# A bf16 map load split in two transfers, so that parts used once are loaded once

## The chip, the cores and the metric

One Trainium2 chip, one of its cores. The metric is the time of one execution on the device, in microseconds, as the median of several runs; lower is better. Engines are named as in the profile: PE (matmul), PEld (its weight load), DVE (vector), ACT (scalar), POOL (GpSimd), SP (the sync engine, which here only issues DMA transfers).

## The reference

The input x is 16 images of 64 channels, 256 x 256. Two layers follow one another:

```
x = x + spectral_conv(group_norm(x)) # 32 x 17 low frequencies, 4 heads of 16 channels
x = x + lorentz_norm(group_norm(x))
```

The second layer treats the 64 channels of a pixel as a point on a hyperboloid:

```
alpha = max(<x, mu>, 1 + eps);  d = arccosh(alpha)
coef  = d / sqrt(alpha^2 - 1)
v     = coef * (x - alpha * mu)
s     = gamma * v' / (sqrt(mean d^2) + eps) + beta # v' : v moved back to the origin
out   = [sqrt(1 + |s|^2), s]
```

What matters here: for each pixel there are two numbers, coef and one called beta in the kernel (made of alpha, mu and channel 0). With them each channel of the output is a product of per-channel numbers and per-pixel numbers, plus x.

## The kernel before

It has three stages with DRAM tensors between them. Stage A (to about 860 us) takes statistics and the low frequencies of x. Stage B (to about 1790 us) works out the per-pixel maps, an image at a time. Stage C (from about 1808 us to the end) makes the output. An image is 16 tiles in stage C (`T`); a tile is 128 partitions of 2048 numbers (`TC`), that is 1 MB. A partition is half a channel, so 64 channels x 2 halves (`s`) give 128.

**The maps.** PE multiplies in bf16 where it spreads the maps over the channels. To keep float32's accuracy, a map is cut into three bf16 parts, high, middle and low, and so is each per-channel factor; six of the nine products are summed: high x (high, middle, low), middle x (high, middle), low x high. So for each map the high part is needed three times, the middle part twice and the low part once, as rows of the moving matrix. Stage B writes eight rows for each pixel to DRAM (`maps`, 8 rows x 2 halves = 16), where the high part already stands twice (line 922 copies it). Stage C loads each of the 16 rows twice, into 32 of the 128 partitions of the tile `c_rt`, every fourth from partition 2. Unused partitions hold zeros, and `MAP_ROWS` says which row meets which part of the factor; its table goes to `misc` before the launch, and stage B builds the weights `keep_lw` from it. Partitions 0 to 63 hold coef's rows, 64 to 127 beta's.

**A tile of stage C**, in two halves of 1024 numbers: PE multiplies the spectral part (line 1175, `c_p_u`), DVE adds x (L1297), PE multiplies maps and factors (line 1187, `c_p_f` and `c_p_p`), DVE multiplies by x (L1307) and writes into the output buffer, ACT takes squares (L1259) and moves `c_p_p` (L1252), POOL adds the two (L1349), and PE sums the squares of all channels (L1201). Channel 0 of an image is made afterwards, in the next image's first tile (DVE lines 1315 to 1319).

**The queue of SP.** All loads and stores of stage C are issued by SP in an order written out by hand. For tile t it issues, each once its own wait is over: the maps of tile t + 2 (L1098), two small loads of the float32 beta map into rows of `keep_mv` (L1100, tensor `bmap`), x of tile t + 2 (L1090), the store of tile t - 2 (L1106). At tiles 5 and 9 it also loads the next image's modes, at tile 7 the dense maps, and at tile 5 it stores channel 0. There are four buffers each of `c_rt`, `keep_mv`, x and the output (`NB`). DVE's L1307 waits until the store that last read its output buffer has landed. The three map transfers of a tile share a semaphore, on which PE waits before the tile (48 = 3 x 16).

Of the kernel before, what the change touches and what calls it, by code (L numbers as in the profile page):

```python
# [20 lines left out]
ALU = mybir.AluOpType  # L21
# [10 lines left out]
G = C // 2  # L32
GN_EPS = 1e-5
EPS = 1e-5
MAP_AT, MAP_STEP = 2, 4
MAP_ROWS = (((0, 0), (1, 0), (3, 0)), ((0, 1), (1, 1)), ((2, 0),))


def constants():

    import numpy as np
    kx, ky = np.arange(KX), np.arange(KY)
    c = {}
    rows = np.arange(H).reshape(128, 2)
    th = 2 * np.pi * rows[:, :, None] * kx / H
    c["dft_h"] = np.concatenate([np.cos(th), -np.sin(th)], 2)
    cols = np.arange(W).reshape(2, 128).T
    tw = 2 * np.pi * cols[:, :, None] * ky / W
    t = np.zeros((128, 2, 2, M2))
    t[:, 0, :, :KY], t[:, 0, :, KY:M2] = np.cos(tw), -np.sin(tw)  # L50
    t[:, 1, :, :KY], t[:, 1, :, KY:M2] = np.sin(tw), np.cos(tw)
    c["dft_w"] = t
    p = np.arange(128)
    same = (p[:, None] // KX == p[None] // KX).astype(float)
    dc = same * (p[:, None] % KX == 0)
    c["sel"] = np.stack([np.ones((128, 128)), dc, same, np.repeat(p[:, None] % KX == 0, 128, 1),
                         np.repeat(p[:, None] == 0, 128, 1)], 1)
    e = np.full((128, 2, KY), 2.0)
    e[:, :, 0] = 0.5
    x = np.full((128, 2, KY), 2.0)  # L60
    x[:, :, 0] = 1.0
    e[p % KX == 0, :, 0] = 0.0
    x[p % KX == 0, :, 0] = 0.0
    c["mode_w"] = np.stack([e, 2 * x], 1)
    hh = 2 * np.pi * kx[:, None] * np.arange(H) / H
    ih = np.zeros((64, H))
    ih[:KX], ih[KX:2 * KX] = np.cos(hh), np.sin(hh)
    c["idft_d"] = ih.reshape(64, 2, 16, 4, 2).transpose(0, 4, 3, 1, 2).reshape(64, H)
    ih[KX] = np.arange(H) >= H // 2
    c["idft_c"] = ih.reshape(64, 2, 2, 16, 2, 2).transpose(0, 2, 4, 3, 5, 1).reshape(64, H)  # L70
    w = 2 * np.pi * ky[:, None] * np.arange(W) / W
    scale = np.where(ky == 0, 1.0, 2.0)[:, None] / N
    iw = np.zeros((64, W))
    iw[:KY], iw[KY:M2] = scale * np.cos(w), -scale * np.sin(w)
    iw[KY] = 0.0
    iw[M2 + 2] = 1.0
    c["idft_w"] = np.tile(iw, (1, 4))
    m = np.zeros((128, 24))
    m[:, 0:4] = p[:, None] // KX == np.arange(4)
    m[:, 4] = np.where(p % KX == 0, -float(N), 0.0)  # L80
    m[:, 5] = np.where(p % KX == 0, 0.0, -1.0)
    m[:, 6] = -m[:, 5]
    for s in range(2):
        m[:, 8 + s] = p % 2 == s
    m[:, 10] = np.where(p // 2 == 0, 1.0, -1.0)
    for a, at in enumerate((12, 18)):
        for part, rows in enumerate(MAP_ROWS):
            for slot, again in rows:
                for s in range(2):
                    m[MAP_AT + MAP_STEP * (16 * a + 4 * slot + 2 * s + again), at + 2 * part + s] = 1.0  # L90
    c["misc"] = m
    return {k: np.ascontiguousarray(v, dtype=np.float32) for k, v in c.items()}

# [498 lines left out]
TC = 2048  # L592
# [19 lines left out]
def stage_b(nc, ctx, io, B, keep):  # L612
    x, spec, stats, bias, cst = io["x"], io["spec"], io["stats"], io["bias"], io["cst"]
    sem = lambda n: ctx.enter_context(nc.semaphore("b_" + n))
    NX, T = 4, HALF // TB
# [4 lines left out]
    maps_v = io["maps"].rearrange("b (q s) (k j n) -> b j (s k) q n", s=2, j=4, n=512)  # L620
# [8 lines left out]
    e_ready, maps_ready, maps_out, beta_out, dmap_out = sem("e_ready"), sem("maps_ready"), sem("maps_out"), sem("beta_out"), sem("dmap_out")  # L629
# [5 lines left out]
    with ExitStack() as mem:  # L635
# [22 lines left out]
        x0d, al, t1, t2, w1, w2, dist, beta = (dn[:, k] for k in range(8))  # L658
        dmap = sb("dmap", [128, 3, 512])
        coef, lmap, x10 = (dmap[:, k] for k in range(3))  # L660
        junk = sb("junk", [128, 512], BF16)
        maps = sb("maps", [128, 8, 512], BF16)
# [200 lines left out]
        def _(dve):  # L863
            V = nc.vector
            ch = Chain(dve, chain)
# [20 lines left out]
            def dense(b, par):  # L886
                dve.wait_ge(x0_in, b * 64 + 64)
                dve.wait_ge(y_mm, b + 1)
                dve.wait_ge(al_mm, b * T + T)
                if not is_at(b, 0):  # L890
                    dve.wait_ge(dmap_out, b * 16)
                    dve.wait_ge(beta_out, b * 64)
                    dve.wait_ge(maps_out, b * 64)
                V.tensor_scalar(al[:], p_al[par][:], col(ac, b), 1.0 + EPS, ALU.add, ALU.max).then_inc(al_read, 1)
                V.scalar_tensor_tensor(out=x10[:], in0=x0d[:], scalar=brow[:, 0:1], in1=p_y[par][:], op0=ALU.add, op1=ALU.add).then_inc(x10_ready, 1)
                dve.wait_ge(al_read, b + 1)
                V.tensor_tensor(t1[:], al[:], al[:], ALU.mult).then_inc(squares_ready, 1)
                ch.step(V.tensor_scalar(t2[:], al[:], 1.0, None, ALU.subtract))
                V.scalar_tensor_tensor(out=t2[:], in0=al[:], scalar=1.0, in1=t2[:], op0=ALU.add, op1=ALU.mult).then_inc(squares_ready, 1)
                dve.wait_ge(x10_ready, b + 1)  # L900
                ch.step(V.tensor_scalar(coef[:], x10[:], col(q2, b), col(q3, b), ALU.mult, ALU.add))
                ch.step(V.scalar_tensor_tensor(out=beta[:], in0=al[:], scalar=s1(5), in1=coef[:], op0=ALU.mult, op1=ALU.add))
                V.scalar_tensor_tensor(out=lmap[:], in0=beta[:], scalar=s1(7), in1=p_ls[par][:], op0=ALU.mult, op1=ALU.add).then_inc(ls_read, 1)
                dve.wait_ge(ls_read, b + 1)
                ch.inc(V.tensor_scalar(lmap[:], lmap[:], col(lc, b), None, ALU.add))
                dve.wait_ge(roots, b * 2 + 2)
                V.tensor_tensor(t1[:], al[:], w2[:], ALU.add).then_inc(e_ready, 1)
                ch.step(V.reciprocal(t2[:], w1[:]))
                dve.wait_ge(logs, b + 1)
                ch.step(V.tensor_tensor(coef[:], dist[:], t2[:], ALU.mult))  # L910
                both = ((coef, 0, w1), (beta, 4, w2))

                for v, k, r in both:
                    ch.inc(V.tensor_copy(maps[:, k], v[:]))
                ch.wait()
                for v, k, r in both:
                    ch.inc(V.tensor_tensor(r[:], v[:], maps[:, k], ALU.subtract))
                ch.wait()
                for v, k, r in both:
                    ch.inc(V.tensor_copy(maps[:, k + 1], r[:]))  # L920
                ch.wait()
                ch.inc(V.tensor_copy(maps[:, 2::4], maps[:, 0::4]))
                ch.inc(V.tensor_tensor(maps[:, 3], w1[:], maps[:, 1], ALU.subtract))
                V.tensor_tensor(maps[:, 7], w2[:], maps[:, 5], ALU.subtract).then_inc(maps_ready, 1)
                ch.wait()
                dve.wait_ge(maps_ready, b + 1)

# [114 lines left out]
def stage_c(nc, ctx, io, B, keep):  # L1042
    x, spec, cst, out = io["x"], io["spec"], io["cst"], io["out"]
    sem = lambda n: ctx.enter_context(nc.semaphore("c_" + n))
    T = HALF // TC
    CH = T // 2
    GR = 2 * T
    NB = 4
# [15 lines left out]
    with ExitStack() as mem:  # L1064
# [20 lines left out]
        def _(sp):  # L1085
# [6 lines left out]
            def load_maps(b, t):  # L1092
                if not (is_at(b, 0) and t < NB):
                    sp.wait_ge(f_mm, b * GR + 2 * (t - NB) + 2)
                if t >= T:
                    b, t = b + 1, t - T
                r, m = rt[t % NB], mv[t % NB]
                sp.dma_start(r[MAP_AT::MAP_STEP], maps_v[b, t].unsqueeze(1).to_broadcast((16, 2, TC))).then_inc(r_in[t % NB], 16)  # L1098
                for at in range(2):
                    sp.dma_start(m[64 * at + M2:64 * at + M2 + 2].rearrange("p (n r) -> p n r", n=2), bmap_v[b, t, at]).then_inc(r_in[t % NB], 16)  # L1100

# [54 lines left out]
        def _(pe):  # L1156
# [7 lines left out]
            def first_layer(b, t, n):  # L1164
                g = b * GR + 2 * t + n
                if n == 0:
                    pe.wait_ge(r_in[t % NB], b * (48 * T // NB) + 48 * (t // NB) + 48)
                    if t % CH == 0:
                        pe.wait_ge(z_sb, b * 16 + 8 * (t // CH) + 8)
                if not (is_at(b, 0) and t == 0 and n == 0):  # L1170
                    pe.wait_ge(u_done, g)
                for r in range(2):
                    for at in range(2):
                        i = 4 * (t % CH) + 2 * n + r
                        last = nc.tensor.matmul(p_u[:, 512 * at + W * r:512 * at + W * r + W], zc[t // CH][64 * at:64 * at + 64, i],  # L1175
                                                mv[t % NB][64 * at:64 * at + 64, W * (2 * n + r):W * (2 * n + r) + W], start=True, stop=True)
                last.then_inc(u_mm, 1)
# [258 lines left out]
```

## Time and profile before

| | |
|---|---|
| median of 3 runs | 3402.9 us (3400.07 to 3404.29) |
| the profiled execution | 3402.9 us, span 3401.3 us |
| busy: PE, DVE, ACT, POOL | 2764.8, 2643.2, 2170.1, 1539.6 us |
| DMA | 1211.86 MB, 356 GB/s over the span |
| stage C | 256 tiles from about 1808 us on |

The span is from the first to the last instruction of the profiled execution; what lies around it is 1.6 us. An engine's busy time is the sum of its instructions; DMA's share is the mean over the core's 16 DMA engines, and it can stand a little above 1, since packets of one engine overlap.

### The profile page before, as it was taken

The page shows a single profiled execution, that of the slowest core. Times are in us where ns is not written, and L with a number is a line of the kernel's source. Part 1 is how long each engine was busy: PE and PEld are TensorE (multiplying, and loading weights), DVE is VectorE, ACT ScalarE, POOL GpSimd, SP SyncE. Part 2 cuts the span into 40 slices and gives each one's busy share as a digit, 9 for nine tenths or more (in the row PEclk, how much of TensorE's full clock was granted, in tenths as well). Part 3 has the DMA queues.
Part 4 walks back from the last instruction along what each step waited for, and adds up shares of the span by engine and source line. Part 5 has one row for each costly group of instructions (what it writes and reads, how often), then busy time and mean ns, then how long its engine had stood idle before and what let it go on. Part 6 is the DMA issues. An engine that isn't in the chain of part 4 may idle for free. (4 is left out here: it accounts for less than half of the span.)

```text
span 3401.3 us, 69785 instructions
## 1 busy us (share of the span) xinstructions
PE 2764.8 (81%) x26146; PEld 1268.5 (37%) x26146; DVE 2643.2 (78%) x2515; ACT 2170.1 (64%) x3122; POOL 1539.6 (45%) x927
## 2 busy tenths in 40 slices
PE   5999999999167777777657998888888888888887
PEld 2444444444012122122114444444444444444443
DVE  0699999999977565564546988888888888888888
ACT  5999999999001110110116887787777787787777
POOL 0012112112112111111215877777777787777778
PEclk9999999999578899889988999999999999999999
DMA  9999999999179999999995999999999999999999
GB/s 377 339 336 338 341 336 340 339 340 342 59 268 374 380 382 401 380 385 404 375 365 224 385 398 395 387 371 374 377 375 384 385 382 368 371 382 375 389 376 350
DMA packets 275913, 1211.86 MB, mean 356 GB/s; under 512 B 30257, under 2 KB 30966, under 8 KB 193398
## 3 DMA queue, kind: packets, MB, share of 16 engines
q1 hardware_dynamic: 256982, 1151.62, 90.1%
q0 software_dynamic: 18720, 57.30, 4.7%
q8 instruction: 148, 2.42, 0.3%
q14 instruction: 63, 0.52, 0.0%
HBM read 892.79 MB, written 315.93 MB: 355 GB/s over the span
## 5 line engine op out<-in xcount | busy, mean ns | idle before, releaser
L1349 POOL TENSOR_TENSOR keep_x<-keep_x,c_pp 128x1024 f32<-128x1024 f32 x512 | 1215.8, 2376 | 363.3 <-DVE keep_x L1307 362.2
L1297 DVE SCALAR_TENSOR_TENSOR keep_x<-keep_x,keep_k,c_p_u 128x1024 f32<-128x1024 f32 x512 | 653.4, 1276 | 122.7 <-PE c_p_u L1175 94.9
L1307 DVE SCALAR_TENSOR_TENSOR keep_x<-c_p_f,keep_k,keep_x 128x1024 f32<-128x1024 f32 x512 | 657.0, 1283 | 116.1 <-DMA out<-keep_x 67.2
L1252 ACT ACTIVATE c_pp<-c_p_p,keep_cols 128x1024 f32<-128x1024 f32 x512 | 571.2, 1116 | 259.0 <-PE c_p_p L1187 258.1
L1175 PE MATMUL c_p_u<-keep_mv,c_zc 64*128 64x256 f32 x4096 | 591.2, 408 | 75.7 <-DVE keep_x L1297 73.8
L1259 ACT ACTIVATE c_sq<-keep_x,keep_cols 128x1024 f32<-128x1024 f32 x512 | 584.8, 1142 | 61.3 <-DVE keep_x L1297 61.2
L247 PE MATMUL a_p_rows<-keep_x,a_dft_h 128*64 128x512 f32 x2048 | 491.0, 604 | 100.0 <-ACT a_rows L354 68.0
L347 ACT ACTIVATE a_junk<-keep_x 128x1024 bf16<-128x1024 f32 x512 | 543.8, 1062 | 26.9 <-DMA keep_x<-in_x 19.6
L1175 PEld LDWEIGHTS c_p_u<-keep_mv,c_zc 64*128 64x128 f32 x4096 | 359.2, 189 | 356.4 <-issue 215.1
L720 PE MATMUL b_p_al<-keep_x,b_awc 128*32 128x512 f32 x2048 | 308.1, 676 | 220.0 <-DMA keep_x<-in_x 191.8
L1187 PE MATMUL c_p_f<-c_rt,keep_lw 64*128 64x512 bf16 x1024 | 312.4, 385 | 114.1 <-DVE keep_x L1307 102.7
L424 DVE TENSOR_TENSOR a_prod<-a_wm,a_xh 128x2176 f32<-128x2176 f32 x128 | 310.3, 2424 | 8.3 <-DVE a_xh L500 4.9
L1187 PE MATMUL c_p_p<-c_rt,keep_lw 64*128 64x512 bf16 x1024 | 315.6, 389 | 0.0
L427 DVE TENSOR_REDUCE a_y<-a_prod 128x68 f32<-128x2176 f32 x128 | 309.8, 2421 | 5.6
L773 ACT ACTIVATE b_zs<-b_p_z 34x512 f32<-34x512 f32 x16 | 9.4, 589 | 464.1 <-PE b_p_zl L731 464.1
L720 PE MATMUL b_p_ls<-keep_x,b_awc 128*32 128x512 f32 x2048 | 299.5, 659 | 0.0
L1201 PE MATMUL c_p_t<-c_sq,c_hw 128*32 128x512 f32 x2048 | 286.6, 633 | 1.3 <-ACT c_sq L1259 1.3
L559 POOL DMA_DIRECT2D spec<-a_y x16 | 9.4, 588 | 598.6 <-DVE a_yrot L435 598.6
L1161 PEld LDWEIGHTS c_p_z<-keep_idft,keep_ys 128*37 128x37 f32 x7936 | 231.7, 114 | 105.2 <-issue 105.2
L1161 PE MATMUL c_p_z<-keep_idft,keep_ys 128*37 128x64 f32 x7936 | 270.8, 221 | 0.0
L247 PEld LDWEIGHTS a_p_rows<-keep_x,a_dft_h 128*64 128x64 f32 x2048 | 131.5, 137 | 360.0 <-ACT a_rows L354 175.5
L876 DVE TENSOR_REDUCE b_vm<-b_prod 64x34 f32<-64x2176 f32 x16 | 67.8, 4238 | 194.9 <-PE b_p_zl L731 194.7
(212 smaller groups left out, 2796.4 us busy)
## 6 DMA issues: line engine op xcount, KB each, us to landing
keep_x<-in_x SPq DMA_DIRECT2D x512, 1024.0 KB, 10.6
keep_x<-in_x SPq DMA_DIRECT2D x128, 2048.0 KB, 20.3
out<-keep_x SPq DMA_DIRECT2D x256, 1024.0 KB, 16.5
c_rt<-maps SPq DMA_DIRECT2D x256, 128.0 KB
maps<-b_maps POOLq DMA_DIRECT2D x64, 256.0 KB, 13.3
dmap<-b_dmap POOLq DMA_DIRECT2D x16, 768.0 KB, 25.1
c_dmap<-dmap SPq DMA_DIRECT2D x16, 768.0 KB, 16.4
b_spt<-spec POOLq DMA_DIRECT2D x32, 296.0 KB, 13.3
```

Source lines behind the costliest of these rows:

```text
L247: last = nc.tensor.matmul(p_rows[i][64 * t:64 * t + 64, :], dft_h[:, j], xt[q % NX][:, t::2, i, j * W:(j + 1) * W], start=(j == 0), stop=( ...
L347: nc.scalar.activation(junk[h % 2][:].rearrange("p (i w) -> p i w", i=2), xt[q % NX][:, h], ACT.Square, accum_out=sq[:, q, h:h + 1]).then_ ...
L424: ch.step(V.tensor_tensor(prod[:].rearrange("p o a n -> p (o a) n"), wm[:, 2 * q:2 * q + 2].rearrange("p o a n -> p (o a) n"), over, ALU.m ...
L720: last = nc.tensor.matmul(out[32 * j:32 * j + 32, :], awc[:, par, kind, 15 - k:47 - k], xt[t % NX][:, at:at + 512], start=(k == 0), stop=F ...
L1161: last = nc.tensor.matmul(p_z[64 * at:64 * at + YS, 64 * c:64 * c + 64], ys[:, 8 * part + c], idft[:, chunk, at], start=True, stop=True)
L1175: last = nc.tensor.matmul(p_u[:, 512 * at + W * r:512 * at + W * r + W], zc[t // CH][64 * at:64 * at + 64, i], mv[t % NB][64 * at:64 * at ...
L1187: last = nc.tensor.matmul(p[:, 512 * k:512 * k + 512], keep["lw"][at:at + 64, b].rearrange("p c s -> p (c s)"), rt[t % NB][at:at + 64, c:c ...
L1252: S.activation(pp[n][:], p_p[:], ACT.Identity, bias=keep["cols"][:, b, 1:2]).then_inc(pp_done, 1)
L1259: S.activation(sq[t % 2][:, 1024 * n:1024 * n + 1024], xt[t % NB][:, 1024 * n:1024 * n + 1024], ACT.Square, scale=keep["cols"][:, b, 0:1]) ...
L1297: V.scalar_tensor_tensor(out=u, in0=u, scalar=kc, in1=p_u[:], op0=ALU.mult, op1=ALU.add).then_inc(u_done, 1)
L1307: V.scalar_tensor_tensor(out=ot[t % NB][:, at], in0=p_f[:], scalar=kinv, in1=xt[t % NB][:, at], op0=ALU.add, op1=ALU.mult).then_inc(f_done, 1)
L1349: P.tensor_tensor(o, o, pp[n][:], ALU.add).then_inc(o_done, 1)
```

## The change

Rows of `maps` are reordered so that the four parts of which two copies in `c_rt` are used (high and middle, of both maps) come first and the four that are used once (a second high, low) come last. Stage C loads the first eight rows (4 parts x 2 halves) twice each, into every eighth partition from 2, and the last eight rows once, into every sixteenth partition from 6. So `c_rt` gets 24 rows in place of 32, by two transfers in place of one. The table of rows follows, and PE waits for four transfers a tile in place of three. Stage B still writes eight rows a map tile; its copy of the high parts has other strides.

```
-MAP_AT, MAP_STEP = 2, 4
-MAP_ROWS = (((0, 0), (1, 0), (3, 0)), ((0, 1), (1, 1)), ((2, 0),))
+TWICE_AT, ONCE_AT = 2, 6
+MAP_ROWS = (((0, 0), (0, 1), (1, 1)), ((2, 0), (2, 1)), ((1, 0),))
...
-            for slot, again in rows:
+            for kind, n in rows:
                 for s in range(2):
-                    m[MAP_AT + MAP_STEP * (16 * a + 4 * slot + 2 * s + again), at + 2 * part + s] = 1.0
+                    row = ONCE_AT + 16 * (4 * a + 2 * n + s) if kind == 1 else TWICE_AT + 8 * (2 * (4 * a + 2 * n + s) + kind // 2)
+                    m[row, at + 2 * part + s] = 1.0
...
-                both = ((coef, 0, w1), (beta, 4, w2))
+                both = ((coef, 0, w1), (beta, 2, w2))
...
-                ch.inc(V.tensor_copy(maps[:, 2::4], maps[:, 0::4]))
-                ch.inc(V.tensor_tensor(maps[:, 3], w1[:], maps[:, 1], ALU.subtract))
-                V.tensor_tensor(maps[:, 7], w2[:], maps[:, 5], ALU.subtract).then_inc(maps_ready, 1)
+                ch.inc(V.tensor_copy(maps[:, 4::2], maps[:, 0:4:2]))
+                ch.inc(V.tensor_tensor(maps[:, 5], w1[:], maps[:, 1], ALU.subtract))
+                V.tensor_tensor(maps[:, 7], w2[:], maps[:, 3], ALU.subtract).then_inc(maps_ready, 1)
...
-                sp.dma_start(r[MAP_AT::MAP_STEP], maps_v[b, t].unsqueeze(1).to_broadcast((16, 2, TC))).then_inc(r_in[t % NB], 16)
+                sp.dma_start(r[TWICE_AT::8], maps_v[b, t, 0:8].unsqueeze(1).to_broadcast((8, 2, TC))).then_inc(r_in[t % NB], 16)
+                sp.dma_start(r[ONCE_AT::16], maps_v[b, t, 8:16]).then_inc(r_in[t % NB], 16)
...
-                    pe.wait_ge(r_in[t % NB], b * (48 * T // NB) + 48 * (t // NB) + 48)
+                    pe.wait_ge(r_in[t % NB], b * (64 * T // NB) + 64 * (t // NB) + 64)
```

## Rows read from the trace of the kernel before

**Rows 1.** The page: busy us (share of the span), then tenths in 40 slices.

```profile
PE 2764.8 (81%) x26146; PEld 1268.5 (37%) x26146; DVE 2643.2 (78%) x2515; ACT 2170.1 (64%) x3122; POOL 1539.6 (45%) x927
...
DMA  9999999999179999999995999999999999999999
```

**Rows 2.** The chain of waits, 1820 to 3401 us: shares by line.

```profile
by line: DMA out<-keep_x 34.8%; DVE keep_x L1307 13.2%; DVE keep_x L1297 11.9%; PE c_p_u L1175 11.3%; PE c_p_t L1201 7.9%; PE c_p_f L1187 5.8%; POOL keep_x L1349 4.5%; issue 3.4%; DVE c_arg L1317 2.2%; PE c_p_z L1161 2.2%; DVE c_arg L1318 0
```

**Rows 3.** The timeline of SP, stores alone: start us, us, engine line operation.

```profile
1825.12 0.37 SPq L1106 DMA_DIRECT2D out<-keep_x  x1
...
1913.61 0.37 SPq L1106 DMA_DIRECT2D out<-keep_x  x1
...
2704.99 0.37 SPq L1106 DMA_DIRECT2D out<-keep_x  x1
...
2721.54 0.37 SPq L1106 DMA_DIRECT2D out<-keep_x  x1
...
2727.07 0.37 SPq L1106 DMA_DIRECT2D out<-keep_x  x1
...
2781.95 0.37 SPq L1106 DMA_DIRECT2D out<-keep_x  x1
...
2804.94 0.37 SPq L1106 DMA_DIRECT2D out<-keep_x  x1
...
3304.64 0.37 SPq L1106 DMA_DIRECT2D out<-keep_x  x1
```

**Rows 4.** The waits, 1913.61 to 3304.64 us: total us, times, longest us.

```profile
DVE keep_x L1307 <- DMA out<-keep_x: 67.2, 102, 1.6
...
DVE keep_x L1297 <- DMA keep_x<-in_x: 23.2, 32, 1.5
PEld c_p_u L1175 <- DMA keep_mv<-bmap: 13.8, 16, 1.1
```

**Rows 5.** The windows: length, busy us of PE, PEld, DVE, ACT, POOL, clock, DMA share, GB/s.

```profile
2704.99:2804.94 99.95, 86.90 (x1024) 43.92 (x1024) 84.70 (x69) 78.80 (x81) 77.19 (x33) 0.98 1.00 380
2706.00:2745.00 39.00, 35.31 (x400) 17.63 (x404) 34.25 (x29) 31.62 (x34) 30.42 (x14) 0.96 0.98 361
2745.00:2805.00 60.00, 51.59 (x628) 26.29 (x620) 49.54 (x40) 47.18 (x48) 46.77 (x20) 1.00 1.02 392
```

**Rows 6.** The chain of waits, 2745 to 2805 us: start us, us, what.

```profile
2749.22 19.50 DMA out<-keep_x
```

**Rows 7.** The timeline of SP, 1820 to 1826 us.

```profile
1820.77 0.54 SPq L1098 DMA_DIRECT2D c_rt<-maps  x1
1821.35 0.74 SPq L1100 DMA_DIRECT2D keep_mv<-bmap  x2
```

**Rows 8.** DMA, 1820.7 to 1823.68 us: packets, then share of 16 engines.

```profile
DMA packets 60, 0.15 MB, mean 50 GB/s; under 512 B 20, under 2 KB 20, under 8 KB 60
...
q1 hardware_dynamic: 60, 0.15, 14.9%
```

**Rows 9.** DMA, 2783.3 to 2806.2 us: packets and issues, KB each, us to landing.

```profile
DMA packets 1424, 9.23 MB, mean 403 GB/s; under 512 B 210, under 2 KB 210, under 8 KB 372
...
keep_x<-in_x SPq DMA_DIRECT2D x4, 1024.0 KB, 16.0
out<-keep_x SPq DMA_DIRECT2D x4, 1024.0 KB, 16.4
c_rt<-maps SPq DMA_DIRECT2D x4, 128.0 KB
keep_mv<-bmap SPq DMA_DIRECT2D x8, 8.0 KB
```

**Rows 10.** Groups of instructions, 200 to 1790 us: busy us, mean ns, idle before.

```profile
L922 DVE COPY b_maps<-b_maps 128x1024 bf16<-128x1024 bf16 x16 | 6.8, 427 | 0.5
```

**Rows 11.** The waits of SP, 2745 to 2805 us: total us, times, longest us.

```profile
SPq L1106 <- POOL keep_x L1349: 16.6, 10, 2.1
SPq L1098 <- PE c_p_p L1187: 12.0, 9, 2.8
```

## The prediction

> **What bounds the kernel now.** I started at the busy shares and the 40 slices [rows 1]. No engine is busy all the time: PE 81%, DVE 78% of the span. The row to notice is the DMA one, whose slices stand at nine tenths or more nearly throughout. The change lives in the third stage (from about 1808 us), so I read the chain of waits of that stage next [rows 2]. It gives 34.8% to the stores of the output, 25.1% to DVE's two operations and 27.2% to PE's four kinds of matmul. So the chain changes hands between DMA and compute.
>
> When does it change hands? The issue times of the stores show it [rows 3]. Image 0 (1825.12 to 1913.61) takes 88.5 us, 5.53 us a tile. A middle image (2704.99 to 2804.94) takes 99.95 us: two tiles in 16.55 us at its start, where DVE also makes channel 0; then tiles at the compute pace (2721.54 to 2727.07 is 5.53); and at the end tiles of 5.75 us (2781.95 to 2804.94 is four tiles in 22.99). The 14 middle images take 1391.03 us (1913.61 to 3304.64), 99.4 us each. The waits over these 14 [rows 4] say what the difference is: DVE waits 67.2 us for stores that free an output buffer and 23.2 us for loads, PE 13.8 us for the bmap load, 104 us or 7.4 us an image. Without them an image would take about 92 us, image 0's 88.5 plus DVE's pause. There is no such DMA wait in image 0.
>
> The windows [rows 5] tell whether DMA gets a rest in the part of the image where compute sets the pace. It hardly does: the DMA share is 1.02 in the last 60 us, 0.98 in the 39 us before, and 1.00 over the image (packets overlap a little, so about 1.02 is full). So the transfers are late everywhere; in the first part the lateness is only stored up in the four-deep buffers, and the last tiles pay for it. A store of that part takes 19.5 us to land and release DVE [rows 6], while four tiles of compute last 22 us.
>
> **Which DMA engine sets that pace.** A transfer is finished when the slowest engine that has a part of it is finished, so how a small transfer is dealt matters. One moment shows it cleanly, the first map loads of the stage, when the queue was empty. SP issued a map load (128 KB) and two bmap loads (8 KB each) [rows 7], and they make 60 packets [rows 8]. Of these, 20 are under 512 B and 40 are larger, and 0.15 MB fits 32 rows of 4 KB and 8 of 2 KB. The 20 small ones are the completion words, one for each engine that took part: 16 for the map load and 2 for each bmap load. The steady part agrees [rows 9]: 4 loads, 4 stores, 4 map loads and 8 bmap loads give 12 x 16 + 8 x 2 = 208, and 210 are counted; 16 words each would be 320. The map load's source has 16 rows outermost and uses 16 engines, the bmap load has 2 rows outermost and uses 2.
>
> So a tile costs most engines 64 + 64 + 8 = 136 KB (its share of x in, out and maps), and two engines 136 + 8 = 144 KB, if both bmap loads go to the same two. At the DMA pace of 5.75 us a tile these two move 144 KB, 0.040 us per KB.
>
> **The change, part by part.**
> The order of parts in the maps tile and the table of rows: the copy at line 922 has the same elements at another stride. It takes 427 ns, 16 times, 6.8 us in all [rows 10], in a stage where loads of x are under way. At most a few tens of ns of it could move: 0. The table itself is worked out before the launch.
>
> The map load becomes two transfers. Twice-used rows: the source is 8 rows, each read twice, 16 destination rows of 4 KB. Once-used rows: 8 rows of 4 KB. Together 24 rows for 32, 96 KB for 128 KB, 8 MB less over 256 tiles. By the pattern read above, the outermost count of 8 gives each of them 8 engines: the first puts two rows (8 KB) on each of eight engines, just what each has now, and the second puts one row more (4 KB) on each of eight. If both take the same eight, and the bmap engines are among these, the two slowest go from 144 to 148 KB a tile, while the other eight fall to 128 KB. The total falls, and the longest share grows. Its price is 4 KB x 0.040 = 0.16 us a tile. From above: in the clean window the engines were busy 14.9% of 16 x 2.98 us, 7.1 us for 144 KB, 0.20 us for 4 KB [rows 8]. I take 0.16, since the steady part is what repeats; one more completion word is inside the rounding.
>
> How many tiles pay? 14 x 16 = 224 middle tiles, if the two engines never rest: 224 x 0.16 = 35.8 us. Only tiles whose pace DMA sets now (60 of 100 us): 0.16 x 60 / 5.75 x 14 = 23 us. The share of 0.98 in the first 39 us speaks for little rest, least of all on the most loaded two, and longer lateness is paid later. I take 35.8, less 0.3 us an image for rest (4.2 us; bounds 0 and 12.8), less 1 us for lighter traffic beside them (32 KB of 2.2 MB), plus 1 us for the ends: image 0 and the last have slack for most of their 32 x 0.16 = 5 us. Sum: 35.8 - 4.2 - 1 + 1, +31 us in whole microseconds.
>
> SP issues one more transfer a tile, 0.54 us by the present map load's row [rows 7], ahead of the bmap loads and of the load of x, with the store behind it. In the last 60 us SP itself waits 28.6 us for POOL and PE (16.6 and 12.0) [rows 11], which covers its 10 x 0.54 us. Without cover, a load of x starts 0.54 us later. DVE has waited for loads 32 times [rows 4], so at most 17 us; I take 0 because the load queues behind other transfers anyway and lands 16.0 us after its issue [rows 9]. PE's threshold, 64 for 48, only counts the fourth transfer. Nothing is queued behind it that was not before.
>
> The Trainium skill ("DMA: Bandwidth & Descriptors", section "Why a DMA increments its semaphore by 16 and not by 1") states that the number of engines is the largest k up to 16 that divides both sides' outermost counts, and that transfers from SP's queue take the lowest-numbered k. The counts of [rows 8] agree with its first half (16, and 2); no row here names an engine. By its second half the two sets of eight coincide and hold the bmap pair, the +0.16 us a tile above; were the once-used rows dealt to the other eight, it would be 0.
>
> Total: the profiled execution took 3402.9 us (span 3401.3), equal to the median of the three runs. 3402.9 + 31 = 3434 us.
>
> **Rivals.**
> *The limit is the sum of traffic, or the rows are spread over all 16 engines: faster.* Then 32 KB less a tile is 2 KB less on each engine, 0.08 us; over 224 tiles 18 us, 3385 us. For it: 1.02 is the share of all 16 engines, not of two, so the other fourteen seem busy too. Against it: they can be ahead and still have a queue. It decides if the longest share falls below 144 KB.
> *The once-used rows land on other engines than the bmap pair, or the change moves nothing that is waited for: the same.* The pair stays at 144 KB, +0 us, 3403 us. For it: no row names the engines.
> *SP's extra issue delays loads of x on top of the deal: slower still.* +31 + 17 = 48 us, 3451 us. Against it: SP waits more than it works.
> *The broadcast load still moves all bytes* would add a transfer for nothing; this ends near the second or the third rival, and has no chance of its own.
>
> **How the numbers follow.** Longest share grows: 0.68. SP's delay on top: 0.05. The same: 0.10. Faster: 0.17. What a measurement of this kernel can tell from no change is 0.2%, 7 us. So slower 0.73, same 0.10, faster 0.17. The first case alone spans 3402.9 + 18 to 3402.9 + 46 (23 us less rest; 224 x 0.20 = 45): 3421 to 3449. The range leaves out most of the faster case and the top: 3397 to 3449.
>
> **What would show it.** In the map load's first clean window: 8 + 8 + 2 + 2 small packets beside 24 rows and 8 short ones, so 20 of 52 (all 16 engines would make 36 of 68). Tiles late in a middle image at 5.9 us, not 5.75; a middle image near 101.7 us; DVE's wait for stores up by 20 us or more; the DMA share over an image down to about 0.97, since eight engines have less to do while the time grows; GB/s down from 380 to about 366. Stages one and two unchanged. Wrong if late tiles stay at 5.75 us (the second rival) or fall towards 5.6 (the first), or if DVE's waits for loads rise rather than those for stores (the third).

## The result, and the profile after

The changed kernel is slower: 3465.8 us against 3401.5 us, medians of four runs each, ratio 1.0167 (95% interval 1.0143 to 1.0192), that is 49 to 65 us. The forecast was 3434 us in a range up to 3449: the direction holds, and the transfers are dealt as forecast; the size is about half of what was measured. Run again beside other kernels it gave 1.0149 (1.0111 to 1.0186). The profiled execution took 3452.0 us, span 3450.4, 49.1 us over the span before. It is the shortest of the first five; they reach from 3452 to 3473 us, where those of before reach from 3398 to 3404. Sixteen further executions of the changed kernel are on record, from 3444 to 3472 us; the median of all 21 is 3456.6 us, 55 us over before, so that the median of four lies rather high. Rows of the profile are read against 49 us, and times of runs against the ratio.

The page (busy us, then the packets of the whole program):

```profile
PE 2772.3 (80%) x26146; PEld 1275.6 (37%) x26146; DVE 2643.4 (77%) x2515; ACT 2170.4 (63%) x3122; POOL 1538.3 (45%) x927
...
DMA packets 273867, 1203.49 MB, mean 349 GB/s; under 512 B 30257, under 2 KB 30966, under 8 KB 191350
```

DVE, ACT and POOL work as long as in [rows 1], within 1.3 us; PE's busy time is 7.5 us longer. 8.4 MB less is moved, and it takes longer. First, how the new transfers are dealt, in the clean window at the start of stage C (the moment of [rows 7, 8]); packets, queues, and the issues that fall in it:

```profile
DMA packets 53, 0.13 MB, mean 42 GB/s; under 512 B 20, under 2 KB 20, under 8 KB 52
...
q1 hardware_dynamic: 52, 0.11, 13.3%
q8 instruction: 1, 0.02, 1.9%
...
c_rt<-maps SPq DMA_DIRECT2D x1, 64.0 KB
c_rt<-maps SPq DMA_DIRECT2D x1, 32.0 KB
keep_mv<-bmap SPq DMA_DIRECT2D x2, 8.0 KB
```

The one packet on q8 is of the kind "instruction". The 52 others are 32 data packets and 20 completion words, 8 + 8 + 2 + 2, as forecast; with 16 engines on both map transfers it would be 68 and 36. This is also what the Trainium skill states in "DMA: Bandwidth & Descriptors", section "Why a DMA increments its semaphore by 16 and not by 1" (engines by the largest count up to 16 that divides both outermost sizes): by that rule 8, and the trace agrees.

The stores on SP's timeline (start us, us; compare [rows 3]):

```profile
1826.14 0.37 SPq L1108 DMA_DIRECT2D out<-keep_x  x1
...
1919.03 0.37 SPq L1108 DMA_DIRECT2D out<-keep_x  x1
...
2909.99 0.37 SPq L1108 DMA_DIRECT2D out<-keep_x  x1
...
2932.87 0.37 SPq L1108 DMA_DIRECT2D out<-keep_x  x1
...
3348.08 0.37 SPq L1108 DMA_DIRECT2D out<-keep_x  x1
```

Image 0 takes 92.9 us where it took 88.5, and the waits for DMA in it, none before, are now 7.6 us. The 14 middle images take 1429.05 us where they took 1391.03: +38.0 us, 2.7 an image. What follows image 14 costs 5.6 us more (its first eleven tiles take 72.8 us, before 67.2). These are 48 of the 49 us. But the four late tiles (2909.99 to 2932.87) take 5.72 us each, no longer than before. Over the 14 images the last four tiles take 5.74 us each before, 5.81 in this profile and 5.73 in a second profile of the changed kernel (e15). The loss lies earlier: the fourth to the tenth tile together take 43.1 us an image where they took 40.7, that is 2.4 of the 2.7 us.

The waits of the same 14 images (total us, times, longest us; compare [rows 4]) and the windows of image 0, of a middle image, and of its first 40 and last 61 us (columns as in [rows 5]):

```profile
DVE keep_x L1309 <- DMA out<-keep_x: 75.6, 112, 1.3
DVE keep_x L1299 <- DMA keep_x<-in_x: 41.4, 34, 3.6
PEld c_p_u L1177 <- DMA keep_mv<-bmap: 24.0, 25, 1.4
...
PE c_p_u L1177 <- DMA keep_mv<-bmap: 1.9, 7, 0.5
```

```profile
1826.14:1919.03 92.89, 84.52 (x1020) 43.09 (x1016) 81.46 (x65) 76.94 (x80) 76.00 (x32) 1.00 1.00 382
2831.65:2932.87 101.22, 88.58 (x1024) 44.71 (x1024) 84.72 (x69) 78.77 (x81) 77.10 (x33) 0.95 0.95 368
2831.65:2872.00 40.35, 35.93 (x400) 18.19 (x404) 35.35 (x30) 31.63 (x34) 30.44 (x14) 0.92 0.87 321
2872.00:2932.87 60.87, 52.65 (x628) 26.52 (x620) 49.37 (x40) 47.15 (x48) 46.66 (x20) 0.97 1.01 399
```

The waits sum to 142.9 us, 38.7 more than the 104.2 of before: this is as much as the 38.0 us that the images lost. The stores' part grew by 8.4, the loads' by 18.2 and the bmap loads' by 12.1. The share of the 16 engines fell to 0.95 over the image and to 0.87 in its first 40 us, where it had been 0.98 (over all 14 images 0.96 at 365 GB/s, before 0.99 at 380). That fits an uneven deal, in which some engines run out of work while the kernel waits for others.

SP changed as well. The wait of SP for ACT just before it issues a load of x, in the same 14 images (total us, times, longest us), first before, then after:

```profile
SPq L1089 <- ACT c_sq L1259: 110.4, 166, 1.6
```

```profile
SPq L1090 <- ACT c_sq L1261: 0.6, 2, 0.3
```

Before, SP was mostly there early, and the load left as soon as its buffer was free. After the change SP comes too late for this nearly always. Its waits of all kinds fell from 745 to 550 us.

### The profile page after: what moved, and what is told of

Its sections match the earlier page's. It is cut to its first block and busy times, and to the rows that moved or that the text cites. A ratio compares the mean times of both kernels' runs of the same rounds, so it can differ in the third digit from the quotient of the medians.

```text
span 3450.4 us, 70041 instructions
## 1 busy us (share of the span) xinstructions
PE 2772.3 (80%) x26146; PEld 1275.6 (37%) x26146; DVE 2643.4 (77%) x2515; ACT 2170.4 (63%) x3122; POOL 1538.3 (45%) x927
## 5 line engine op out<-in xcount | busy, mean ns | idle before, releaser
L1177 PE MATMUL c_p_u<-keep_mv,c_zc 64*128 64x256 f32 x4096 | 601.9, 414 | 94.7 <-DVE keep_x L1299 90.9
```

## The experiments

Fifteen kernels ran, each timed beside the kernel before. The table orders them by the load of the most loaded engines, in KB a tile; "pair" is the two engines with the bmap loads, "six" the rest of the first eight, "eight" the others. The loads are worked out from the transfers; those with a bmap load on POOL assume that POOL's transfers spread evenly. "SP" is the number of map and bmap transfers that SP issues a tile.

| kernel | pair | six | eight | SP | ratio to before (95%) | us |
|---|---|---|---|---|---|---|
| e4 no bmap | 136 | 136 | 136 | 1 | 0.9806 (0.9779 to 0.9833) | -66 |
| e7 both bmap on POOL | 137 | 137 | 137 | 1 | 0.9998 (0.9985 to 1.0010) | -1 |
| e8 even, both on POOL | 137 | 137 | 133 | 2 | 0.9982 (0.9971 to 0.9993) | -6 |
| e5 changed, no bmap | 140 | 140 | 128 | 2 | 0.9936 (0.9915 to 0.9957) | -22 |
| e6 one bmap on POOL | 140.5 | 136.5 | 136.5 | 2 | 0.9879 (0.9863 to 0.9896) | -41 |
| e9 even, one on POOL | 140.5 | 136.5 | 132.5 | 3 | 0.9863 (0.9843 to 0.9883) | -47 |
| before | 144 | 136 | 136 | 3 | 1 | 0 |
| e3 even | 144 | 136 | 132 | 4 | 1.0003 (0.9991 to 1.0016) | +1 |
| e2 before, cut in two | 144 | 136 | 136 | 4 | 1.0027 (1.0012 to 1.0041) | +9 |
| e12 deal over 8, no bmap | 144 | 144 | 128 | 2 | 1.0067 (1.0050 to 1.0084) | +23 |
| e10 changed, one on POOL | 144.5 | 140.5 | 128.5 | 3 | 1.0003 (0.9990 to 1.0016) | +1 |
| e11 changed, half of the once rows | 146 | 138 | 128 | 4 | 1.0042 (1.0025 to 1.0059) | +14 |
| changed | 148 | 140 | 128 | 4 | 1.0167 (1.0143 to 1.0192) | +57 |
| e13 pair alone | 148 | 136 | 136 | 4 | 1.0119 (1.0081 to 1.0158) | +41 |
| e14 pair alone, twice | 152 | 136 | 136 | 5 | 1.0306 (1.0263 to 1.0349) | +104 |
| e1 deal over 8 | 152 | 144 | 128 | 4 | 1.0353 (1.0322 to 1.0384) | +120 |

Code below is shortened: `.then_inc(...)`, the thresholds that PE waits for and the guards at the ends are left out. The last column is the ratio less one, times the before of the same job (3408 us; for the changed kernel 3401).

**More on the eight engines (e1).** The once-used rows loaded twice as well, so that the bytes are those of before.

```
-sp.dma_start(r[ONCE_AT::16], maps_v[b, t, 8:16])
+sp.dma_start(r[ONCE_AT::8], maps_v[b, t, 8:16].unsqueeze(1).to_broadcast((8, 2, TC)))
```

> The changed kernel with the once-used rows loaded twice as well: two transfers a tile, each 8 rows read twice, 128 KB in all as before the change. If each is dealt over 8 engines, the engines with the bmap loads carry 152 KB a tile (before 144, changed 148) and the total is that of before. Theory A (the longest share of an engine sets the time): twice the step of the changed kernel and more, as image 0 has no slack left either: 256 x 0.32 = 82 us, up to 130 us over before; clearly slower than the changed kernel. Theory B (the cost is the fourth transfer that SP issues): as the changed kernel, +50 to +65 us. Theory C (total traffic): +0 to +20 us.

Measured +120 us with exactly the traffic of before, in the range that the longest share gives and far above the other two. Its waits in stage C:

```profile
DVE keep_x L1309 <- DMA out<-keep_x: 110.9, 142, 1.5
DVE keep_x L1299 <- DMA keep_x<-in_x: 78.5, 47, 4.5
PEld c_p_u L1177 <- DMA keep_mv<-bmap: 34.9, 32, 2.2
```

Together 224 us over the stage; over the 14 middle images it is 207, twice the 104 of [rows 4]. Total traffic as the cause is out.

**A fourth transfer, nothing else (e2).**

```
-sp.dma_start(r[MAP_AT::MAP_STEP], maps_v[b, t].unsqueeze(1).to_broadcast((16, 2, TC)))
+for again in range(2):
+    sp.dma_start(r[MAP_AT + MAP_STEP * again::2 * MAP_STEP], maps_v[b, t])
```

> The kernel before with its map load cut into two transfers of all 16 rows once each, each over 16 engines: same bytes, same share of each engine as before (144 KB on the bmap engines), same rows in the same partitions, but four transfers a tile. Theory A: no change, within 7 us. Theory B (SP's fourth transfer): all of the +50 to +65 us of the changed kernel. A mixture: the part of it that the fourth transfer costs.

+9 us (4 to 14): neither theory alone. The fourth transfer costs a little, 0.036 us a tile, which the prediction took as 0. The same bytes on the same engines were 111 us faster than when dealt over eight (e1): 0.43 us a tile for 8 KB more on each of the first eight (and 8 KB less on the others).

**The even deal (e3).** 24 rows as in the change, other shares. Stage B stores the rows in an order in which the eight that are needed again are neighbours, and the table follows.

```
+sp.dma_start(r[2::8], maps_v[b, t])
+sp.dma_start(r[6::16], maps_v[b, t, 4:12])
```

> 24 rows in two transfers as in the changed kernel, but the first is all 16 rows once (16 engines, one row each) and the second 8 rows once more (8 engines, one row each): 96 KB, and the bmap engines carry 144 KB as before, the others of the first eight 136, the rest 132. Theory A: the same as before or a few us faster (0 to -15). Theory B: +50 to +65 us, as the changed kernel. If the number of 4 KB rows that cross into the first eight engines were not what matters, this would equal the changed kernel.

+1 us (-3 to +5). It moves the same 96 KB in the same number of transfers as the changed kernel, and differs by 4 KB less on each of the first eight engines and 4 KB more on each of the others. The changed kernel is 56 us slower than this one (1.0167 against 1.0003; 50 us by its second measurement). Against e2, the 32 KB less a tile are worth 8 us. Its stores at the ends of the 14 middle images:

```profile
1913.37 0.37 SPq L1108 DMA_DIRECT2D out<-keep_x  x1
...
3301.19 0.37 SPq L1108 DMA_DIRECT2D out<-keep_x  x1
```

1387.8 us, where the changed kernel has 1429.05: 41.2 us or 0.184 us a tile for the 4 KB. The same of e2:

```profile
1913.40 0.37 SPq L1107 DMA_DIRECT2D out<-keep_x  x1
...
3314.13 0.37 SPq L1107 DMA_DIRECT2D out<-keep_x  x1
```

1400.7 us, 9.7 more than before.

**No bmap loads (e4), and the change without them (e5).** Both leave out the bmap values of all tiles but the first four.

```
-for at in range(2):
+for at in range(2 if b == 0 and t < NB else 0):
```

> The kernel before without its bmap loads after the first four tiles (it leaves out the later tiles' bmap values): all 16 engines carry 136 KB, two transfers of 8 KB less a tile. Theory A with the bmap pair as the longest share: 8 KB x 0.040 = 0.32 us less a tile, so 50 to 75 us faster, nearly all of the 104 us of DMA waits at most. If the pair is not what sets the pace (total traffic, 16 KB of 2.2 MB): 5 to 10 us faster, plus whatever SP's two issues cost.

> The changed kernel without its bmap loads after the first four tiles (it leaves out the later tiles' bmap values): the first eight engines carry 140 KB a tile, the others 128, against 136 on all in the kernel before without bmap, which took 66 us less than before. Theory A (the one or two most loaded engines set the pace): 140 is still below the 144 of before, and late tiles were already at the compute pace of 5.54 us with 136, so most of the change's loss goes with the bmap loads: 20 to 60 us faster than before. Rival (the eight with the third row, or the fourth transfer, cost by themselves): the loss of 57 us stays on top of the 66 us gain, about 10 us faster than before or none.

e4 is 66 us faster, for 16 KB less of 2.2 MB a tile. Its waits for DMA over stage C are nearly gone:

```profile
DVE keep_x L1307 <- DMA out<-keep_x: 12.9, 19, 1.4
DVE keep_x L1297 <- DMA keep_x<-in_x: 0.8, 2, 0.5
```

So with the two small loads most of the 104 us in [rows 4] goes. Two transfers of SP a tile go with them; if each were worth the 9 us of e2, this would be 18 of the 66. e5 was expected 20 to 60 us faster and is 22: at the lower edge. On the kernel without bmap loads the change costs 44 us, though its most loaded engines carry only 140 KB. Now there are eight of them, which points beyond the pair.

**bmap on another queue (e6, e7, e8).** POOL issues one or both of a tile's bmap loads, after its second add, for the tile four ahead, with semaphores of their own.

```
 for n in range(2):
     add(b, t, n)
+pool.wait_ge(f_mm, b * GR + 2 * t + 2)
+pool.dma_start(m, bmap_v[b, t + NB, at]).then_inc(m_in[t % NB], 16)
```

> The kernel before, with one of a tile's two bmap loads issued by POOL on its own queue (same bytes). The Trainium skill's page says that such transfers start at a cursor that goes round the engines; then the fixed pair falls from 144 to about 140 KB plus a share of 1. Theory A: 0.16 to 0.22 us less a tile, 30 to 50 us faster, if POOL (busy 4.76 of 5.54 us a tile) bears one issue of some 0.6 us. If POOL's transfers go to the same two engines, or POOL's issue time counts: no change, or slower by up to 30 us.

> The kernel before, with both bmap loads issued by POOL: all engines at about 137 KB. POOL then has 4.76 + 1.2 = 5.96 us a tile, above the compute pace of 5.54 us but below the mean of 6.2 us. Theory A without POOL as bound: 50 to 66 us faster, as the kernel without bmap loads. With POOL as the new bound: late tiles at 5.96 us or more, no gain or a loss of up to 40 us.

> The 24-row load dealt evenly (16 rows once over 16 engines, 8 rows once more over 8) with both bmap loads on POOL: SP issues two transfers fewer than the changed kernel, the first eight engines carry 136 KB, the others 132. As the one before, and up to 8 us better, which is what 32 KB less a tile was worth between the two kernels with four transfers.

One load on POOL: 41 us faster, with all bytes moved. The waits over stage C fall from 104 to 43 us:

```profile
DVE keep_x L1309 <- DMA out<-keep_x: 31.6, 44, 1.8
PEld c_p_u L1177 <- DMA keep_mv<-bmap: 5.9, 7, 0.8
DVE keep_x L1299 <- DMA keep_x<-in_x: 5.4, 9, 0.9
```

What the expectation says of a cursor is stated in the Trainium skill ("DMA: Bandwidth & Descriptors", section "Why a DMA increments its semaphore by 16 and not by 1"); the gain fits it, but no row here shows on which engine a packet ran. Both loads on POOL: no change. DMA waits are gone (stores 2.8 us), and another wait stands in their place; waits of e7 over stage C, then POOL's timeline for one tile:

```profile
ACT c_pp L1254 <- POOL keep_x L1351: 216.7, 210, 2.3
```

```profile
2759.95 4.69 POOL L1351 TENSOR_TENSOR keep_x<-keep_x,c_pp 128x1024 f32<-128x1024 f32 x2
...
2764.59 1.12 POOL L1374 DMA_DIRECT2D keep_mv<-bmap  x2
2765.72 2.38 POOL L1351 TENSOR_TENSOR keep_x<-keep_x,c_pp 128x1024 f32<-128x1024 f32 x1
```

From one tile's first add to the next tile's is 5.77 us, two adds and two issues without a gap. The last eleven tiles of a middle image take 5.75 to 5.78 us each: there POOL has become the bound. The same holds for e8, which gains 6 us.

**Both ideas (e9).** The even deal and one bmap load on POOL.

> The 24 rows dealt evenly (16 rows once over 16 engines, 8 rows once more over 8) and one of the two bmap loads on POOL: about 141 KB on the engine pair, 137 on the others of the first eight, 133 on the rest. If the effects add: the 42 us of POOL's one bmap load, and 0 to 8 us more for 32 KB less a tile, so 3355 to 3370 us, the fastest so far. If the gain of the lighter load is hidden by now because compute sets the pace in most tiles: equal to the kernel with that bmap load on POOL alone.

3359.4 us, ratio 0.9863 (0.9843 to 0.9883): 47 us faster than before and about 100 us faster than the changed kernel. It is level with e6 (0.9879) within the intervals; the lighter load adds little once few tiles wait for DMA.

**The change with one bmap load on POOL (e10), half of the once-used rows (e11), eight engines at 144 (e12).** e10 is the changed kernel with the edit of e6. e11 leaves the once-used rows (a second high, low) out of the second half of each tile:

```
-sp.dma_start(r[ONCE_AT::16], maps_v[b, t, 8:16])
+sp.dma_start(r[ONCE_AT::16, 0:TC // 2], maps_v[b, t, 8:16, 0:TC // 2])
```

e12 is e1 with the edit of e4.

> The changed kernel with one of the two bmap loads on POOL: 145 KB on the pair, 141 on the other six of the first eight, 129 on the rest. If only the most loaded engines count, this is like the kernel before (144): -5 to +10 us. If all eight with the third map row count by themselves, as the 44 us between the two kernels without bmap loads hint: +10 to +30 us.

> The changed kernel with the once-used rows loaded for the first half of each tile only (it leaves the low parts out of the second half): 2 KB in place of 4 on each of the first eight engines, 146 KB on the pair, same number of transfers and packets. If the loss goes by bytes: half of the 56 us between the even deal and the changed kernel, so +25 to +35 us over before. If it goes by packets or completion words on an engine: still +50 us or more. If it is all the fourth transfer: +57 us.

> 128 KB of map rows in two transfers dealt over the first eight engines, without bmap loads after the first four tiles (it leaves out the later tiles' bmap values): 144 KB on eight engines, 128 on the others, two transfers fewer for SP than the first experiment. The kernel before has 144 KB on two engines only. If the longest share alone counts: as before, -10 to +5 us. If eight late engines cost more than two (their packets also slow each other): +10 to +50 us.

e10 takes the time of before (+1 us), as a most loaded pair of 144.5 KB should; the same edit was worth 50 to 56 us here and 41 on the kernel before. Against e9, which has 4 KB less on each of the first eight and as many transfers of SP, e10 is 48 us slower. e11: +14 us, less than half of the loss for half of the bytes. The price is not the same for each KB here: 13 us from 144 (e3) to 146, 43 us from 146 to 148 (37 by the changed kernel's second measurement). It does not go by packets or completion words, of which e11 has as many as the changed kernel. e12: +23 us with 144 on eight engines, where 144 on two is 0. So a longest share costs more if eight engines have it. Without bmap loads the price is even: 44 us from 136 to 140 KB (e4 to e5) and 45 us from 140 to 144 (e5 to e12).

**The pair alone (e13, e14), and the changed kernel again (e15).** One or two more bmap loads a tile into a spare tile that nothing reads.

```
+for at in range(1): # e14: range(2)
+    sp.dma_start(spare[t % NB][64 * at:64 * at + 2].rearrange("p (n r) -> p n r", n=2), bmap_v[b, t, at])
```

> The kernel before with one bmap load more a tile, into a spare tile that nothing reads: 148 KB on the engine pair, 136 on all others, four transfers a tile as in the changed kernel, and 40 KB a tile more in all than it. Only the pair differs from the kernel with the map load cut in two (+9 us). If the pair alone sets the pace: as the changed kernel, +45 to +65 us. If the other six of the first eight count too (140 KB there in the changed kernel, 136 here): less, +20 to +45 us.

> The kernel before with both bmap loads issued twice, the second time into a spare tile: 152 KB on the pair, 136 on the others, five transfers a tile. The deal over eight engines with 152 on the pair and 144 on the other six took 120 us more than before. If the pair alone counts: +100 to +135 us (the fifth transfer adds some 9). If the six count too: +60 to +100 us.

> The changed kernel again, on the same chip as the two with the heavier pair, so that the three can be compared: +49 to +65 us as measured, and the spread of its executions, 3452 to 3473 us, comes again if it belongs to the kernel.

In one job: pair alone at 148 KB 3446.3 us, changed kernel 3456.6, before 3407.7. The 41 us of e13 lie in the range expected if the six other engines count too (20 to 45). And 41 against 51 is not yet a fair comparison, since e13 moves 40 KB a tile more than the changed kernel. The fair one is e13 against e2, with as many transfers of SP and the pair alone heavier: 32 us for 4 KB more on the pair. The changed kernel against e3 has 4 KB more on all eight: 50 to 56 us. So the pair explains about 30 us and the six others about 20. The four profiles, counted from the first store on, give 27 and 51 us; by the intervals of the medians the 20 is uncertain by 17 to 19. With 152: 104 us, where e1, whose six engines have 144, took 120. It lies at the edge of both its ranges, has a fifth transfer and 16 KB more in all, and does not decide. The waits of e13 over stage C:

```profile
DVE keep_x L1310 <- DMA out<-keep_x: 94.2, 133, 1.4
DVE keep_x L1300 <- DMA keep_x<-in_x: 39.0, 41, 1.9
PEld c_p_u L1178 <- DMA c_spare<-bmap: 30.9, 30, 1.5
```

A transfer that nobody reads moves 8 KB over two engines and costs 41 us, some 9 of them as a fourth transfer. e15 repeats the size (+51 us); its executions reach from 3453 to 3465 us, and those of before in this job from 3396 to 3418, so that the wider spread is not the changed kernel's own.

## Why the prediction missed the size

- **The bound and the deal: right.** DMA sets the pace through its most loaded engines (e13 against e2: 32 us for 4 KB more on two of them). Each new transfer goes to eight engines (20 small packets of 52), and they include the bmap pair: e10, e13 and e3 order themselves by the pair's load.
- **The step that failed is the price of the longer share.** The prediction says "the two slowest go from 144 to 148 KB a tile" and "Its price is 4 KB x 0.040 = 0.16 us a tile". It prices the pair alone. That the six other engines go from 136 to 140 KB stands in no term. For the pair the sum, 35.8 less 4.2, meets the 32 us of e13 against e2, but by luck: in the profiles only 21 of them lie in the middle images, where the forecast put all. For all eight the runs show 50 to 56 us (the changed kernel against e3), so about 20 us were put at nothing. That a load on eight engines costs time without any pair is shown by e5 against e4: 44 us.
- **SP's fourth transfer: forecast 0**, as SP waits more than it works. Measured +9 us (e2). That SP has time to issue does not make the transfer free. What in it costs 0.036 us a tile was not separated.
- **The credit for lighter traffic: forecast -1, measured -8** (e3 against e2). It nearly cancels the fourth transfer, by luck. Single profiled executions, from the first store to the end, give +13.6 (e2 against before), -16.2 (e3 against e2) and +50.7 us (changed against e3), together 48.1. Each of these carries the spread between executions, some 10 us.
- **The same by place.** In the profile the middle images lost 38.0 us, where 35.8 - 4.2 - 1 gives 30.6. The ends were forecast at +1 and measured at +10: image 0 grew by 4.4 us and the last tiles by 5.6. I took their slack for whole because no DMA wait stood there. Part of this is not the 4 KB: image 0 takes 91.6 us in e2 at the loads of before, and 88.5 in e3; in e15 it takes 90.6. And 35.8 - 4.2 - 1 + 1 is 31.6, so that the forecast should have read +32.
- **The rival "sum of traffic": wrong** (e1 against e2: 111 us at equal traffic). **The rival "other engines than the pair": wrong**: it would have given e3 and the changed kernel one time. I had taken it for visible in late tiles that stay at 5.75 us. They did stay (5.72), and yet this rival is false: that sign was badly chosen.
- **The rival "SP's extra issue delays loads of x" is right in part.** Its sign came true: DVE's waits for loads rose by 18.2 us, those for stores by 8.4 where 20 or more were forecast, and SP's slack ahead of the loads of x is gone (110.4 to 0.6 us). But in e2 that slack is nearly gone too (8.5 us), and e2 loses only 9 us. Where SP keeps some of it (47.8 us in e10, 79.3 in e9), 4 KB more on the eight engines still cost 48 us. So the load carries the larger part of the loss, and this sign does not tell the two apart.
- **Other signs.** A middle image takes 102.1 us (forecast 101.7), and the share of the engines is 0.96 at 365 GB/s (forecast 0.97 and 366).
- **From the profile to the medians.** 38.0 + 4.4 + 5.6 us are 48 of the 49.1 us of the profiled execution. The ratio of the first job gives 8 us more, the 21 executions together 6, and e15 51 us in all, so that this looks like variation between executions.

Open stays how the price depends on the load: it steepens from 144 to 148 KB in the kernels with bmap loads, and is even from 136 to 144 KB in those without. The split into about 30 us for the pair and 20 for the six rests on differences between kernels that also differ in other ways: the changed kernel reads each twice-used row by a broadcast, e3 does not (before and e4 do). TensorE's granted clock over the 14 images is 0.96 where it was 0.98, and PE's busy time there 15.8 us longer; whether this is more than a consequence of the waits was not tried. Nor was it tried whether packets of a few late engines slow one another in memory.

## What to carry to other kernels

When DMA sets the pace, count the bytes of each engine, not of the kernel, and price every engine that gets more, not the fullest alone: a transfer with an outermost count below 16 loads a few engines, and a cut of 25% in its bytes can lengthen the longest share. Small loads of two rows can be a good part of what the kernel waits for; find them by the completion words in a quiet window. If an edit makes a share longer, charge all tiles for it, also those whose waits do not show it yet, because lateness is stored in the buffers and paid later.

## What the runs showed that I had not expected

- Two loads of 8 KB a tile, 0.7% of the traffic, cost 66 us of 3408, their issue included (e4). Moving one to POOL's queue gives 41 us back (e6), until POOL's issue time, 0.56 us each, makes POOL the bound at 5.77 us a tile (e7).
- Cutting one transfer into two with the same bytes on the same engines costs 9 us over 256 tiles (e2).
- The last four tiles of an image take 5.74 us each with 144 KB on the pair, and 5.81 and 5.73 with 148. The loss appears earlier in the image, most of all in the wait for loads of x: 23.2 to 41.4 us.
- 4 KB more on eight engines cost 44 to 56 us in four pairs of kernels (e4 and e5, e5 and e12, e9 and e10, e3 and the changed one), whether the other eight engines got 8 KB less, 4 KB less or as much as before.
